# Attention scores from 32-partition strips: q and k of each head stacked in a strip of its own, two sets of stacks, the batch loop written out

## The diff under test

Each head of a group gets 32 partitions: 24 rows of stacked q or k (three copies of 8 rows), two rows for the negated maximum (high and low part) in the q stack, ones against them in the k stack, and the rest unused. The product of a head reads its strip alone, 24 rows for M and 26 for E. `k_st` takes the shape of `q_st`, a quarter of `k_one`, and there are two of each stack, for even and odd batches, as well as of the spill in DRAM. So both halves of the next batch's stacks are read back in one go. Tiles go through the heads of a group first and then through the columns or rows, so neighbouring tiles use different strips. The loop over batches 2 to 5 is written out. The pattern of zeros and ones for `k_one` goes; the k stacks are set to one.

```diff
+HEAD_ROWS = 32
+STACK = 3 * DK
+STACK_C = STACK + 2
+STACKED = 2 * 3 * HG * 16
...
-    qk_dram = nc.dram_tensor("qk_dram", [P, 4, L], F32, kind="Internal").ap()
+    qk_dram = nc.dram_tensor("qk_dram", [2, P, 4, L], F32, kind="Internal").ap()
...
-        q_st = sb("q_st", [P, NG, L], FR)
-        k_one = sb("k_one", [P, H, L], FR)
+        q_st = [sb(f"q_st{i}", [P, NG, L], FR) for i in range(2)]
+        k_st = [sb(f"k_st{i}", [P, NG, L], FR) for i in range(2)]
...
-            body(0, True, False, False, 2)
-            body(1, False, True, False, 2)
-            with eng.Fori(2, NB - 2) as b:
-                body(b, False, False, False, 2)
-            body(NB - 2, False, False, False, 1)
-            body(NB - 1, False, False, True, 0)
+            for b in range(NB):
+                body(b, b == 0, b == 1, b == NB - 1, min(2, NB - 1 - b))
...
                     for copy in copies:
-                        q_piece, k_piece = ((0, 2), (1, 2), (0, 3))[copy]
...
-                        sp.dma_start(q_st[rows, groups, :].bitcast(F32), src).then_inc(stacked[half], 16)
...
-                            sp.dma_start(dst.bitcast(F32), src).then_inc(stacked[half], 16)
+                        for stack, piece in zip((q_st[b % 2], k_st[b % 2]), ((0, 2), (1, 2), (0, 3))[copy]):
+                            for j in range(HG):
+                                row = HEAD_ROWS * j + DK * copy
+                                src = qk_dram[b % 2, :, piece, :].rearrange("(g r) n -> r g n", g=NG)
+                                sp.dma_start(stack[row:row + DK, groups, :].bitcast(F32),
+                                             src[DK * j:DK * j + DK, groups, :]).then_inc(stacked[half], 16)
...
                     if not last:
-                        for half in range(2):
-                            sp.wait_ge(stacked[half], 240 * b + 240)
                         spill_qk(b + 1, False)
                         sp.wait_ge(S["qk_spilled"], 16 * b + 32)
-                        part(sp)
-                        sp.wait_ge(S["e_done"], N_ST * b + N_ST // 2)
-                        stack_qk(b + 1, 0, range(2))
+                        if not first:
+                            sp.wait_ge(S["e_done"], N_ST * b)
+                        stack_qk(b + 1, 0, range(3))
                     place_c(b, 3)
                     if not last:
-                        stack_qk(b + 1, 0, range(2, 3))
+                        stack_qk(b + 1, 1, range(3))
...
-                        head, t = i // NT, i % NT
+                        g, t, j = i // (HG * NT), i // HG % NT, i % HG
+                        rows = slice(HEAD_ROWS * j, HEAD_ROWS * j + STACK)
...
-                        mm(ps[:, m_bank(i), :], q_st[0:C_ROW, head // HG, t * P:(t + 1) * P], k_one[0:C_ROW, head, :],
+                        mm(ps[:, m_bank(i), :], q_st[b % 2][rows, g, t * P:(t + 1) * P], k_st[b % 2][rows, g, :],
                            start=True, stop=True).then_inc(S["m_done"], 1)
...
-                    mt = k % NT
-                    mm(ps[:, e_bank(n), :], k_one[0:C_END, g * HG + k // NT, mt * P:(mt + 1) * P],
-                       q_st[0:C_END, g, :], start=True, stop=True).then_inc(S["e_done"], 1)
+                    mt, j = k // HG, k % HG
+                    rows = slice(HEAD_ROWS * j, HEAD_ROWS * j + STACK_C)
+                    mm(ps[:, e_bank(n), :], k_st[b % 2][rows, g, mt * P:(mt + 1) * P], q_st[b % 2][rows, g, :], start=True,
+                       stop=True).then_inc(S["e_done"], 1)
...
-                for g in range(2):
-                    k_patterns(g)
```

More of the change, by code:

```diff
@@ L49 @@
 M_TWO_BANKS = 48
-C_END = 104
-C_ROW = 96
-FIRST = {"ident": P, "ones_pattern": HG, "ln1_w": 1, "ln1_b": 1, "w_qkv": 3 * D}
+HEAD_ROWS = 32
+STACK = 3 * DK
+STACK_C = STACK + 2
+STACKED = 2 * 3 * HG * 16
+FIRST = {"ident": P, "ln1_w": 1, "ln1_b": 1, "w_qkv": 3 * D}
 SETUP = {"conv_blk": TAPS * NC * P, "w_h": NC * D, "cproj": NC * D}
@@ L103, in fused_block @@
         w_h_sb, cproj_sb, fcT_sb, outT_sb = chunked("w_h"), chunked("cproj"), chunked("fcT"), chunked("outT")
-        ident, pat_sb, wqkv_sb = loaded["ident"], loaded["ones_pattern"], loaded["w_qkv"]
+        ident, wqkv_sb = loaded["ident"], loaded["w_qkv"]
         ln1w_sb, ln1b_sb, ln2w_sb, ln2b_sb = loaded["ln1_w"], loaded["ln1_b"], loaded["ln2_w"], loaded["ln2_b"]
@@ L320, in spill_qk @@
                     sp.wait_ge(S["qk_split"], 2 * b + 2)
-                    sp.dma_start(qk_dram, qk_hl[:].bitcast(F32)).then_inc(S["qk_spilled"], 16)
+                    if b > 1:
+                        for half in range(2):
+                            sp.wait_ge(stacked[half], STACKED * (b - 1))
+                    sp.dma_start(qk_dram[b % 2], qk_hl[:].bitcast(F32)).then_inc(S["qk_spilled"], 16)
                 def stack_qk(b, half, copies):
@@ L326, in stack_qk @@
                     for copy in copies:
-                        q_piece, k_piece = ((0, 2), (1, 2), (0, 3))[copy]
-                        rows = slice(32 * copy, 32 * copy + 32)
-                        src = qk_dram[:, q_piece, :].rearrange("(g r) n -> r g n", g=NG)[:, groups, :]
-                        sp.dma_start(q_st[rows, groups, :].bitcast(F32), src).then_inc(stacked[half], 16)
[L331 to L335, removed]
-                            sp.dma_start(dst.bitcast(F32), src).then_inc(stacked[half], 16)
+                        for stack, piece in zip((q_st[b % 2], k_st[b % 2]), ((0, 2), (1, 2), (0, 3))[copy]):
[4 more added lines that the diff above has]
+                                             src[DK * j:DK * j + DK, groups, :]).then_inc(stacked[half], 16)
                 def place_c(b, g):
                     sp.wait_ge(S["crow_ready"], NG * b + g + 1)
-                    sp.dma_start(q_st[C_ROW:C_ROW + 2 * HG, g, :].bitcast(F32),
-                                 crow[:].bitcast(F32)).then_inc(c_placed[g], 16)
+                    for high_low in range(2):
+                        rows = q_st[b % 2][STACK + high_low:P:HEAD_ROWS, g, :]
+                        sp.dma_start(rows.bitcast(F32), crow[high_low * HG:high_low * HG + HG, :].bitcast(F32))\
+                            .then_inc(c_placed[g], 16)
                 load_x(0, True)
@@ L355, in _ @@
                 stack_qk(0, 0, range(3))
+                stack_qk(0, 1, range(3))
                 def body(b, first, second, last, left):
-                    if not first:
-                        part(sp)
-                        sp.wait_ge(S["e_done"], N_ST * b)
-                    stack_qk(b, 1, range(3))
                     place_c(b, 0)
@@ L655, in body @@
                                 a_tap(b, c, j)
-                        pe.wait_ge(stacked[0], 240)
+                        pe.wait_ge(stacked[0], STACKED)
                         m_tiles(b, 0, 32, True)
@@ L662, in body @@
                         f_proj(b - 1)
-                    pe.wait_ge(stacked[1], 240 * b + 240)
+                    pe.wait_ge(stacked[1], STACKED * (b + 1))
                     m_tiles(b, 32, 33)
@@ L678, in body @@
                     for g in range(NG):
-                        pe.wait_ge(c_placed[g], 16 * b + 16)
+                        pe.wait_ge(c_placed[g], 32 * b + 32)
                         for k in range(HG * NT):
@@ L733, in body @@
                                 if k == NEXT_AT:
-                                    pe.wait_ge(stacked[0], 240 * b + 480)
+                                    pe.wait_ge(stacked[0], STACKED * (b + 2))
                                 m_tiles(b + 1, early(k), early(k + 1))
@@ L848, in exp_step @@
                             act.wait_ge(S["pv_done"], NG * b + g - 1)
-                    A(prob[:, (g % 2) * HG + k // NT, k % NT, :], ps[:, e_bank(n), :], ACT.Exp,
+                    A(prob[:, (g % 2) * HG + k % HG, k // HG, :], ps[:, e_bank(n), :], ACT.Exp,
                       scale=SCALE).then_inc(S["exp_done"], 1)
@@ L860, in c_row @@
                     if g > 0:
-                        act.wait_ge(c_placed[g - 1], 16 * b + 16)
+                        act.wait_ge(c_placed[g - 1], 32 * b + 32)
                     elif not first:
-                        act.wait_ge(c_placed[NG - 1], 16 * b)
+                        act.wait_ge(c_placed[NG - 1], 32 * b)
                     A(crow[:], ps[0:2 * HG, 7, :], ACT.Copy).then_inc(S["crow_ready"], 1)
@@ L1124, in _ @@
                 V.memset(v_sb[:, :, :, DK:DK + 1], 1.0).then_inc(S["ones_set"], 1)
-                def k_patterns(g):
-                    return V.tensor_copy(k_one[:, g * HG:(g + 1) * HG, :],
-                                         pat_sb[:].rearrange("p (j o) -> p j o", o=1).to_broadcast([P, HG, L]))
+                for stack in k_st:
+                    ins = V.memset(stack[:].bitcast(F32).rearrange("p g n -> p (g n)"), 1.0)
+                ins.then_inc(S["ones_set"], 1)
                 def p_stats(b, first):
@@ L1183, in _ @@
                 p_stats(0, True)
```

(12 more changed lines are left out.)

## The program it belongs to

```python
x = hidden_states
xn = layernorm(x)
s = attn_ref(xn, ...)            # gated projection, conv of 4 taps, layernorm, small MLP
# ffn_ref: attention, then a mixture of experts
y = layernorm(xn)
q, k, v = split_heads(y @ w_qkv)                     # 16 heads of 8 channels
p = softmax(q @ k.T / sqrt(8))                       # 512 x 512 for each head
h = xn + merge_heads(p @ v) @ w_proj
h = h + expert_of_each_token(layernorm(h))           # 8 experts, the one of the largest gate
x = x + s * silu(h)
```

## The kernel as it stood

| what | value |
|---|---|
| median of 3 runs | 879.09 us (878.23 to 880.71) |
| profiled execution's span | 874.5 us |
| TensorE busy | 757.3 us (87%) |
| VectorE busy | 528.5 us (60%) |
| ScalarE busy | 439.2 us (50%) |
| GpSimd busy | 163.9 us (19%) |
| chain of waits by engine | PE 59%, issue 14%, DVE 9%, ACT 6%, POOL 6%, DMA 3% |

### One profiled run, no edit

How to read it: one execution, slowest core, us unless ns; L and a number is a source line. 1 busy time by engine, 2 the same in 40 slices (tenths; PEclk the granted TensorE clock), 3 DMA queues, 4 the chain that set the end, 5 groups by cost and what they waited for, 6 DMA issues and landing times.

```text
span 874.5 us, 12962 instructions
## 1 busy us (share of the span) xinstructions
PE 757.3 (87%) x3744; PEld 433.3 (50%) x3744; DVE 528.5 (60%) x1232; ACT 439.2 (50%) x844; POOL 163.9 (19%) x199
## 2 busy tenths in 40 slices
PE   3899999999999999998999999999999930799991
PEld 2545346545554654455346535654554320587770
DVE  5768478847885787579568847783785040122221
ACT  1017743774467257726753774377357710355550
POOL 2101101210211021003101210120021010166663
PEclk8759999999999999999999999999999965799996
DMA  3300210221031104001210121012101019688760
GB/s 122 121 1 13 99 37 2 75 86 37 2 122 39 36 2 145 22 28 60 98 36 1 62 97 36 2 62 85 37 3 61 2 37 204 220 266 268 261 236 1
DMA packets 35559, 68.23 MB, mean 78 GB/s; under 512 B 5422, under 2 KB 13615, under 8 KB 34497
## 3 DMA queue, kind: packets, MB, share of 16 engines
q1 hardware_dynamic: 31424, 57.24, 20.8%
q0 software_dynamic: 4096, 10.52, 3.5%
HBM read 43.59 MB, written 24.67 MB: 78 GB/s over the span
## 4 chain that ended last, share of the span: by engine, by line
PE 59%; issue 14%; DVE 9%; ACT 6%; POOL 6%; DMA 3%; SPq 1%; POOLq 0%; ACTq 0%; DVEq 0%
PE ps L545 13%; PE ps L516 12%; PE ps L535 11%; PE ps L457 5%; POOL out_dram L1094 4%; DVE mx L1226 4%; ACT prob L849 3%; PE ps L467 2%; POOL prob L1089 2%; DMA rows_dram<-pad 2%; DVE row L1279 2%; PE ps L451 1%; PE ps L557 1%; PE ps L494 1%; DVE prob L1476 1%
## 5 line engine op out<-in xcount | busy, mean ns | idle before, releaser
L1226 DVE TENSOR_REDUCE mx<-ps 128x1 f32<-128x512 f32 x512 | 332.6, 684 | 115.4 <-PE ps L516 113.9
L849 ACT ACTIVATE prob<-ps 128x512 f32<-128x512 f32 x512 | 280.0, 596 | 125.6 <-PE ps L535 122.5
L535 PE MATMUL ps<-q_st,k_one 104*128 104x512 f32 x512 | 225.2, 473 | 16.5 <-ACT prob L849 16.4
L516 PE MATMUL ps<-k_one,q_st 96*128 96x512 f32 x512 | 224.2, 455 | 14.1 <-DVE mx L1226 13.5
L516 PEld LDWEIGHTS ps<-k_one,q_st 96*128 96x128 f32 x512 | 97.4, 195 | 123.1 <-DVE mx L1226 98.7
L535 PEld LDWEIGHTS ps<-q_st,k_one 104*128 104x128 f32 x512 | 92.5, 189 | 118.8 <-ACT prob L849 86.9
L545 PE MATMUL ps<-prob,v_sb 128*32 128x512 f32 x1024 | 135.8, 604 | 1.8 <-ACT yraw L856 0.8
L1041 POOL TENSOR_TENSOR f_rs<-f_ve,neg_half 128x4 f32<-128x4 f32 x8 | 8.1, 1015 | 353.9 <-DVE f_ve L1271 353.9
L1094 POOL DMA_INDIRECT out_dram<-prob,out_no x48 | 49.1, 1024 | 40.0 <-DVE out_no L1469 28.6
L457 PE MATMUL ps<-xnT_hl,wc_hl 128*128 128x512 f32 x192 | 52.7, 401 | 0.0
L856 ACT ACTIVATE yraw<-ps 128x512 f32<-128x512 f32 x32 | 19.1, 597 | 59.2 <-PE ps L557 49.6
(11 more groups left out here) (172 smaller groups left out, 788.6 us busy)
## 6 DMA issues: line engine op xcount, KB each, us to landing
prob<-rows_dram SPq DMA_DIRECT2D x24, 513.0 KB, 3.8
prob<-w_exp_dram SPq DMA_DIRECT2D x24, 512.0 KB, 4.6
qk_dram<-qk_hl SPq DMA_DIRECT2D x8, 1024.0 KB, 3.9
q_st<-qk_dram SPq DMA_DIRECT2D x48, 128.0 KB
k_one<-qk_dram SPq DMA_DIRECT2D x192, 32.0 KB
rows_dram<-pad SPq DMA_DIRECT2D x9, 513.0 KB, 12.9
x_tok<-x_dram SPq DMA_DIRECT2D x8, 256.0 KB, 3.2
row<-x_dram SPq DMA_DIRECT2D x8, 256.0 KB, 2.8
```

Of the source, the lines that this page charges most:

```text
L516: mm(ps[:, m_bank(i), :], q_st[0:C_ROW, head // HG, t * P:(t + 1) * P], k_one[0:C_ROW, head, :], start=True, stop=True).then_inc(S["m_done ...
L535: mm(ps[:, e_bank(n), :], k_one[0:C_END, g * HG + k // NT, mt * P:(mt + 1) * P], q_st[0:C_END, g, :], start=True, stop=True).then_inc(S["e ...
L849: A(prob[:, (g % 2) * HG + k // NT, k % NT, :], ps[:, e_bank(n), :], ACT.Exp, scale=SCALE).then_inc(S["exp_done"], 1)
L1226: V.tensor_reduce(mx[:, head // HG, t, head % HG:head % HG + 1], ps[:, m_bank(i), :], AX.X, ALU.max).then_inc(S["max_done"], 1)
```

## Expected

TensorE was taken to bound most of the batch loop; 2.7 us gained less 2.2 us lost gave net -0.5 us a batch, over eight batches 4 us of 879.1, so 875 us, range 857 to 894.

## Timing with the edit

New time over old: 1.2298, so slower.

The changed kernel takes 1091.07 us (median of 4 executions, 1073.66 to 1110.77) against 879.30 us of the kernel before, timed beside it. It is 212 us slower. Two of the four executions were in a slower state, the profiled one (1093.59 us) among them; the ratio, 1.2298 with a 95% interval of 1.2205 to 1.2392, is of the other two, 1073.66 and 1088.56 us, by which the loss is 202 us. The profiled execution has a span of 1091.4 us (before 874.5).

The account below looks back on a forecast made before the run.

Parts of the forecast that it names:

- The step that failed: Score products M and E in the batch loop: fewer rows alone save nothing, only products streaming side by side do.
- the way it gave for the time to end slower (901 us): Entering and leaving strips both drain, 0.4 us for each of eleven Ms; groups 0 and 1 gain nothing; slower chance 0.38.
- Overlap: Batch loop: score products of neighbouring strips stream side by side on TensorE, gaining 2.7 us a batch.
- Group 3: Where M and E alternate with P·V, 192 to 205.7 us: products side by side should give about 1.2 us.
- Group 2: From 181 to 192 us: ScalarE leaves 1.7 us, of which 0.5 us was counted as gain.
- The drain: Convolution stage: strips make each M a change of array shape; eleven single Ms at 0.2 us cost 2.2 us a batch.
- The late placement: Group 3's negated maxima queue behind 24 stack issues, about 8 us from 180.1 us, landing just before needed at 192 us.

## Review

### Why the prediction was wrong

**The cause.** The kernel went from 879.30 to 1091.07 us since its score products, narrowed from 96 and 104 rows to 24 and 26, ran with TensorE at half clock over much of the batch loop. With the products widened to 120 and 122 rows, and everything else of the change left in, the kernel took 904.28 us and the loop's granted clock rose from 0.71 to 0.99 (1.00 before the change). With M alone narrowed to 32 rows in the kernel before, it took 1167.44 and 1191.22 us, and the loop of the slower execution was granted 0.74. The changed kernel's own four executions stand in the order of their mean clocks over the whole span: 1073.66 us at 0.742, 1088.56 at 0.733, 1093.59 at 0.715 and 1110.77 at 0.700. A half-clock stretch makes all products longer, the untouched ones too: eight P·V products took 1.87 us instead of 0.99 us. VectorE and ScalarE then waited for TensorE: the row maxima stood 281 us waiting for M where it was 114 us before, the exponentials 261 us waiting for E where it was 123 us.

**The step that failed.** The prediction said that a smaller row count alone saves nothing and went on as if it cost nothing: every term was taken from durations at clock 1.00, and the clock occurs in no term, nor in the way it gave for the time to end slower (901 us). The row count did have an effect, on the clock, and this is nine tenths of the outcome: 187 of the 212 us went when the products were widened and nothing else of the change was undone. One row stood there to be read as a warning: the granted clock of the first slices was already below 1.00 in the kernel before (0.53 from 40 to 60 us). It was not a proof, since there Ms of 96 rows waited for VectorE one after another, and no product was narrow.

**Overlap.** The prediction expected score products of neighbouring strips to stream side by side, worth 2.7 us a batch. They do: an E, an M and another E start together at 313.79 us, and 396 of 690 neighbouring pairs start within 0.1 us. With neighbours put into the same strip (70 such pairs left) the kernel took 1245.61 us, 155 us more than the change. But that gain was measured at the low clock, against narrow products in a row, and holds a further fall of the loop's clock from 0.71 to 0.62. At full clock little of it was seen. Group 3, where M and E alternate with P·V, was forecast to gain 1.2 us; at most its first stretch, of eight P·V products, five M and four E, ran at clock 1.00 in the strip kernels, before the clock fell. It took as long there as in the kernel before (the first row is the kernel before, the second the strips with the maxima placed early):

```profile
core 0: us, PE busy (x) PEld busy (x) DVE busy (x) ACT busy (x) POOL busy (x), PEclk, DMA share, GB/s
193.83:197.37 3.54, 3.54 (x18) 1.61 (x17) 2.83 (x6) 2.40 (x5) 0.00 (x0) 1.00 0.00 0
...
350.90:354.46 3.56, 3.56 (x19) 1.43 (x18) 3.56 (x7) 3.06 (x6) 0.00 (x0) 1.00 0.55 70
```

The nine such stretches at clock 1.00 in the traces of the changed kernel and of the one with the early placement took 3.53 to 3.64 us. Group 2, from which 0.5 us was counted, took 11.5 us instead of 11.0 us. So the term of 2.7 us a batch is not borne out at full clock either; what held these stretches was not separated. The Trainium skill, "TensorE: Matmul & The Clock Gate", section "Part 3: Packing small matmuls — row/col tiling", says that several products placed in different 32x32 tiles of the array run at the same time; the trace agrees, with the starts at 313.79 us. The same page, section "Why this matters for your kernels", says that a single product over 32 rows takes as long as one over 128. With M alone narrowed, M over 32 rows and E over 104 rows, in alternation, took 0.72 us each in the chain at the low clock, so the trace agrees where the clock is equal; but the clock was not equal to that of the kernel before, and the measurement decides: the narrower M cost 288 us or more.

**The drain.** The prediction charged 2.2 us a batch to the convolution stage for changes of the array's shape, 0.2 us for each of eleven Ms, and named 0.4 us each as the risk. The stage went from 16.8 to 20.3 us at clock 1.00, that is 3.5 us: an M among convolution products took 0.42 us instead of 0.23 us, and three convolution products behind it 0.88 us instead of 0.69 us, so some 0.38 us for the way in and out. Nine of the eleven Ms pay it; the other two stand between 32-column products and took 0.43 us before, too. The mechanism was right and the term too small, since the way out was left out of it; the risk that it named was nearer. The Trainium skill, "TensorEngine Tiling (Array Packing)", section "Key Properties", says that changing the mode drains the engine, and these rows agree.

**The late placement.** The negated maxima of group 3 were forecast to land just before they are needed; they landed late, and TensorE stood idle for 2.03 us. The 24 stack reads ahead of them took 9.75 us to issue (335.31 to 345.06 us) where 8 us were forecast. With the products at full width, issuing them earlier took the time from 904.28 to 899.36 us, 4.9 us in all. In the strip kernel the effect was lost in the scatter.

**What stays open.** With 56 and 58 rows the clock was 0.84, between the strips' 0.71 and the full rows' 0.99, at as many changes of shape. So the rows matter by themselves; how far the idle time of the shape changes adds to it was not separated. Rows are not all of it: with 32 rows for M and the full 104 for E, and nothing running side by side, the clock was 0.74, and with all products at 24 and 26 rows and little side by side it was 0.62. Why narrow products lower the clock, no run shows. The written-out loop and the doubled stacks were not run by themselves; in the full-width kernel with the early placement all of them together leave about 20 us (899.36 us). In its profiled execution the start is 14.7 us longer than in the kernel before, 8.9 us of it that experiment's own, and the loop 8.8 us longer.

### What to carry to other kernels

Before narrowing a product, ask what it does to TensorE's clock, and read the granted clock of every stage beside the busy shares: at half clock the engine looks busier (95% of groups 0 and 1 here) while everything behind it waits. Streaming side by side pays only if it outweighs the lower clock and the drains, so compare with the wide products and not with narrow ones in a row (155 us against narrow ones in a row here, and 212 us lost against the wide ones). A kernel that keeps the narrow layout but reads full rows answers this in one run.

### What the runs showed of the hardware

The granted clock of TensorE took two levels in the stretches above, 1.00 (2.4 GHz) and 0.50 (1.2 GHz); values between are means over both. In the changed kernel it fell from 1.00 to 0.50 in groups 0 and 1, after the engine had gone from the convolution stage's full-width products to score products of 24 and 26 rows and had waited 1.63 us there for row maxima. It stayed at 0.50 to the end of that stage, though TensorE was busy for 35.47 of its 37.40 us. It was back at 1.00 in group 2, where E alternates with P·V over 128 rows. The wait is not needed for the fall: with the maxima placed early, the clock fell at 355.1 us after 3.50 us without a pause. Nor does such a wait suffice: the kernel before waits 1.34 us at the same place and keeps 1.00, and the kernel with full rows keeps the late placement at 0.99.

A busy share near 100% does not show that the clock is full, with wide products either: in the kernel before, from 40 to 60 us, TensorE counts as busy for 18.54 of 20.00 us at 0.53, with Ms of 96 rows that follow one another at the pace of VectorE's row maxima. A product's time on the profile holds its way through the array: at 192 us, at clock 1.00, Ms and Es that start 0.24 us apart are shown with 0.40 us each.

By stages the changes of shape do not explain the falls: the convolution stage, with eleven single Ms and 24 changes in 20.3 us, held 1.00.

With the tile order of the change, the loop's mean clock rose with the rows of the score products: 0.71 and 0.72 at 24 and 26, 0.84 at 56 and 58, 0.99 and 1.00 at 120 and 122 (1.00 at 96 and 104 in the kernel before). It was 0.62 at 24 and 26 when few of them ran side by side, and 0.74 with M at 32 and E at 104.

The times of the kernels with strips scatter: the changed kernel's four executions span 37 us, those of the kernel before 2.5 us. The one profiled execution of each is therefore only a sample of where the clock fell.
